# A decoder layer on one core: the token masks of the next batch are transposed at the end of an iteration of the mixture instead of ahead of the second choice's products

## The chip, the core and the metric

The kernel runs on one core of one Trainium2 chip. The metric is device time in microseconds. Three runs of the kernel before gave 1118.73, 1119.10 and 1120.71 us; their median is 1119.1 us.

## What is computed

The reference is a decoder layer with three sublayers, each followed by a residual and a layer norm: a gated linear attention, an "expert" attention with quantised products, and a mixture of experts with low-rank adapters. The change lies in the mixture. Cut to that, for 4 batches of 512 tokens of width 512:

```python
logits = xf @ gate_w.T
top_w, top_i = jax.lax.top_k(logits, TOP_K)          # 2 of 8 experts for each token
routing = jax.nn.softmax(top_w, axis=-1)
base1 = xf @ w1.T
base3 = xf @ w3.T
def expert_step(acc, p):
    A1, B1, A3, B3, A2, B2, we = p
    h1 = base1 + xf @ A1.T @ B1.T * LORA_SCALE
    h3 = base3 + xf @ A3.T @ B3.T * LORA_SCALE
    act = jax.nn.silu(h1) * h3
    out = act @ w2.T + act @ A2.T @ B2.T * LORA_SCALE
    return (acc + we[:, None] * out, None)
```

All experts share w1, w3 and w2 and differ by their adapters alone.

## The kernel before, in words

Every engine runs its own program, written out in order; semaphores join them. The mixture is a loop over 44 tiles n = 11 b + f: four batches b, and eleven tiles f of 128 hidden channels. All 512 tokens of a batch are one matmul's columns. Each float32 product is split in three (`matmul_split`, lines 218 to 220), and the two halves of an operand are made by ACT (the high part) and by DVE or POOL (the low part).

An iteration n on TensorE (PE), in its written order:

- `up_base` and `up_first` for i = 0 and 1: 12 + 3 matmuls each into the two banks of `s_ps` (base product and first choice). `up_base(n, 0)` waits for the silu of the second choice of n - 1 (`swish_ready`), `up_base(n, 1)` for that iteration's last `hid`.
- `beside(b, f, 0)`: work for other batches, if any here.
- pieces of the down product (`piece`, two tiles each) into `ring` banks 2 and 3.
- `beside(b, f, 1)`: more work for other batches.
- `second_up(n, 0)` and `second_up(n, 1)` (line 1955): 3 + 3 matmuls that turn the first choice's result in `s_ps` into the second choice's. The first waits for the silu of the first choice, the second for the product `hid` of the first choice.
- `adapters(n - 1)`: 3 + 3 matmuls into `n_ps`.

DVE's `activation(n, choice)` (lines 1532 and 1538) multiplies the silu by the weight and by the other bank; ACT's `silu_out` (L1056) makes the silu from `s_ps`; POOL's `hid_sum` (L773) adds the two choices; ACT's `hid_high` (L1062, L1066) and DVE's `hid_low` (L1543, L1546) split them for the down product and the adapters.

The next batch is prepared in eight steps, one for each half of an iteration; `prepare_phase` says which step falls where. Three batches are prepared inside the loop: the steps 4 and 5 lie in (b, f) = (0, 9), (1, 7) and (2, 9), called places one, two and three here, and the steps 6 and 7 in the iteration after each. At those steps:

- step 4, DVE: `choose_second` (L1467 to L1492, ending with `coef`), then `token_masks` (two casts into `masks`, L1510). They stand between `activation(n, 0)` and `activation(n, 1)`.
- step 4, POOL: `adapter_rows` (eight multiplications into `um_own`, L787), ahead of `hid_sum(n)`.
- step 5, PE: `masks_transposed` (eight 128x128 bf16 transposes, L2047) into a `ring` bank; it waits for `masks_ready`.
- step 5, ACT, after `hid_high(n)`: `softmax_exp` (L1020) and `mask_out` (L1042), then `up_high(n + 2)` (L991), `down_high(n + 1)` (L1000) and the silu of n + 1. DVE's `token_weights` (L1515 to L1522) follows the exponential.
- step 6, PE, in `beside(b, f, 0)` of iteration n + 1: `weights_transposed` (L2056) for two rows, into the two banks that `mask_out` and earlier steps free, then `rows_transposed` (L2037), whose banks `weight_out` on ACT (L1050) must have drained. `weight_out` stands in ACT's program behind the first silu of n + 1. Only then do the pieces of n + 1 follow.

```python
def masks_transposed(b):
    k, before = aux_slot(b, MT)
    pe.wait_ge(masks_ready, 2 * b + 2)
    pe.wait_ge(drained[k], before)
```

Of the kernel before, what the change touches and what calls it, by code (L numbers as in the profile page):

```python
# [54 lines left out]
def prepare_phase(b, f, late):  # L55

    if b == 0 and (f, late) in ((5, 1), (6, 0)):
        return f - 5
    step = 2 * (f - (5 if b == 1 else 7)) + late
    return step if b + 1 < B and (2 if b == 0 else 0) <= step <= 7 else None  # L60


def expert_beside(b, f, late):

    return {
        (0, 0, 0): (2, 1, (SW, WT0)), (0, 0, 1): (2, 1, OX[:2]), (0, 1, 0): (2, 1, OX[2:]),
        (0, 1, 1): (3, 0, (MX, MW)), (0, 2, 1): (3, 0, (RS, SS)), (0, 5, 0): (3, 0, (XT0, XT1)),
        (0, 6, 0): (3, 0, (SW,)), (0, 6, 1): (3, 0, (WT0, WT1)), (0, 7, 0): (3, 0, OX[:2]), (0, 7, 1): (3, 0, OX[2:]),
        (2, 1, 0): (3, 1, (MX, MW)), (2, 2, 0): (3, 1, (RS, SS)), (2, 3, 1): (3, 1, (XT0,)),
        (2, 4, 0): (3, 1, (SW, WT0)), (2, 4, 1): (3, 1, OX[:2]), (2, 5, 0): (3, 1, OX[2:]),  # L70
    }.get((b, f, late))
# [103 lines left out]
def aux_slot(b, item):  # L175
    return PLACES["p", b, 0, item]
# [40 lines left out]
def matmul_split(pe, out, lhs_hi, lhs_lo, rhs_hi, rhs_lo, start, stop):  # L217
    pe.matmul(out, lhs_hi, rhs_hi, start=start, stop=False)  # L218
    pe.matmul(out, lhs_lo, rhs_hi, start=False, stop=False)  # L219
    return pe.matmul(out, lhs_hi, rhs_lo, start=False, stop=stop)  # L220
# [52 lines left out]
def decoder_layer(nc, a, out):  # L273
# [5 lines left out]
    with ExitStack() as ctx:  # L279
# [152 lines left out]
        def um_of(b):  # L432
            tensor = x3_even if b == 0 else um_own
            return tensor[:, :, :].rearrange("p t (a s m) -> p t a s m", a=2, s=2)
# [1348 lines left out]
        def _(pe):  # L1783
# [77 lines left out]
            def maxima(e, which):  # L1861
                for i, item in enumerate((MX, MW)):
                    k, free, _ = expert_slot(e, which, item)
                    pe.wait_ge((x_top_ready, w_top_ready)[i][which], e + 1)
                    need(pe, drained[k], free)
                    for c in range(CHANNELS[which] // P):
                        last = pe.transpose(ring[k][:, bass.ts(c, P)], top[:, i, bass.ts(c, P)], ident[:, :])
                    last.then_inc(filled[k], 1)

            def channel_rows(e, which):  # L1870

                C = CHANNELS[which]
                for i, item in enumerate((RS, SS)):
                    k, free, _ = expert_slot(e, which, item)
                    pe.wait_ge(s_ready[which], e + 1)
                    need(pe, drained[k], free)
                    for c in range(C // P):
                        last = pe.transpose(ring[k][:, bass.ts(c, P)],
                                            tiny[:, 3 - i, c:c + 1].to_broadcast([P, P]), ident[:, :])
                    last.then_inc(filled[k], 1)  # L1880

            def transposed(e, which, i):
                pairs = CHANNELS[which] // P // 2
                for j in range(pairs):
                    pe.wait_ge(q_ready[which], (2 * e + i) * pairs + j + 1)
                    k, free, _ = expert_slot(e, which, ((XT0, XT1), (WT0, WT1))[i][j])
                    need(pe, drained[k], free)
                    half = ring[k][:, :].bitcast(BF16).rearrange("p (c t m) -> p c t m", c=2, t=TT)
                    for c in range(2):
                        for t in range(TT):  # L1890
                            last = pe.transpose(half[:, c, t, :], q[i][:, t, bass.ts(2 * j + c, P)],
                                                ident16[:, :])
                    last.then_inc(filled[k], 1)

            def weight_scales(e, which):
                k, free, _ = expert_slot(e, which, SW)
                pe.wait_ge(scale_ready[which], 2 * e + 2)
                need(pe, drained[k], free)
                for c in range(KT):
                    last = pe.transpose(ring[k][:, bass.ts(c, P)], scale[:, 1, c:c + 1].to_broadcast([P, P]),  # L1900
                                        ident[:, :])
                last.then_inc(filled[k], 1)
# [56 lines left out]
            def adapters(n):  # L1959
                b, f = divmod(n, FT)  # L1960
                pe.wait_ge(hid_lo_ready, 2 * n + 2)
                pe.wait_ge(down_lo_ready, n + 1)
                if n == 0:
                    pe.wait_ge(gated, 2 * B * TT)
                    pe.wait_ge(den_ready, B * TT)
                if f == 0 and b:
                    pe.wait_ge(z_masked, 2 * b)
                s = n % 4
                matmul_split(pe, z_ps[1][:, :], down_hi[s][:, 0:P], down_lo[s][:, 0:P],
                             second_hi[:, :], second_lo[:, :], f == 0, f == FT - 1)  # L1970
                matmul_split(pe, z_ps[0][:, :], down_hi[s][:, 0:P], down_lo[s][:, 0:P],
                             sum_hi[s][:, :], sum_lo[s][:, :], f == 0, f == FT - 1).then_inc(z_done, 1)
# [58 lines left out]
            def rows_transposed(b, pair):  # L2031
                pe.wait_ge(um_ready, 2 * b + pair + 1)
                for a in (2 * pair, 2 * pair + 1):
                    k, before = aux_slot(b, UM0 + a)
                    pe.wait_ge(drained[k], before)
                    for t in range(TT):
                        last = pe.transpose(ring[k][:, bass.ts(t, P)], um_of(b)[:, t, a // 2, a % 2, :], ident[:, :])  # L2037
                    last.then_inc(filled[k], 1)
# [5 lines that stand above are left out]
                half = ring[k][:, :].bitcast(BF16).rearrange("p (a t m) -> p a t m", a=2, t=TT)  # L2044
                for a in range(2):
                    for t in range(TT):
                        last = pe.transpose(half[:, a, t, :], masks[:, a, t, :, :].rearrange("p e r -> p (e r)"),  # L2047
                                            ident16[:, :])
                last.then_inc(filled[k], 1)
# [82 lines left out]
            def beside(b, f, late):  # L2132
                e, which, items = expert_beside(b, f, late) or (0, 0, ())
                if MX in items:
                    maxima(e, which)
                if RS in items:
                    channel_rows(e, which)
                if XT0 in items:
                    transposed(e, which, 0)
                if SW in items:  # L2140
                    weight_scales(e, which)
                if WT0 in items:
                    transposed(e, which, 1)
                if OX[0] in items:
                    linear(e, which, range(0, 2))
                if OX[2] in items:
                    linear(e, which, range(2, 4))
                step = prepare_phase(b, f, late)
                if step in (0, 1):
                    x_transposed(b + 1, step)  # L2150
                if step in (2, 3):
                    adapters_in(b + 1, step - 2)
                if step == 5:
                    masks_transposed(b + 1)
                if step == 6:
                    weights_transposed(b + 1, 0)
                    weights_transposed(b + 1, 1)
                if step in (6, 7):
                    rows_transposed(b + 1, step - 6)

            for n in range(N_TILES):
                b, f = divmod(n, FT)
                for i in range(2):
                    if n:
                        up_base(n, i)
                    up_first(n, i)
                beside(b, f, 0)
                for one in PIECES.get(n, []):
                    piece(*one)
                beside(b, f, 1)  # L2170
                second_up(n, 0)
                second_up(n, 1)
                if n:
                    adapters(n - 1)
            rest = PIECES[N_TILES]
            for one in rest[:2]:
                piece(*one)
# [71 lines left out]
```

## Time and profile before

| | |
|---|---|
| median of three runs | 1119.1 us |
| lowest, highest | 1118.73, 1120.71 us |
| span of the profiled execution | 1118.0 us |
| busy PE / weight loads / DVE | 1002.3 / 804.6 / 771.6 us |
| busy ACT / POOL | 458.0 / 471.7 us |
| mean granted TensorE clock | 0.954 of 2.4 GHz |

The profiled execution shows its span, from its first instruction to its last, and no time beside that; the median of the runs is 1.1 us above this span. Times in the trace count from the start of the span. The engine names are PE (matmul), PEld (weight load), DVE (VectorE), ACT (ScalarE), POOL (GpSimd) and SP (the queue that issues most DMAs). A row's idle time is that of the engine just ahead of it, with what ended it. The granted clock is 1.00 at 2.4 GHz and 0.50 at 1.2 GHz.

### The profile page before, as it was taken

Reading aid. Unit: us, or ns where it says so; the run is one execution under the profiler, and the core shown is the slowest. Engines: PE = TensorE matmul, PEld = TensorE weight load, DVE = VectorE, ACT = ScalarE, POOL = GpSimd, SP = SyncE. Lnnn points to the kernel's source line nnn. Section 1 sums busy time; section 2 is a strip of 40 time slices with the busy share of each in tenths; the row PEclk is TensorE's granted clock in tenths of the full one; section 3 lists DMA queues with packets and bytes.
Section 4 is the critical chain, followed back from the end, with each engine's and each line's share of the span. In section 5 each row is a group of like instructions: output and inputs, shape, how many; then the busy total and the mean of one; then the engine's idle time right before and its main releaser. Section 6 shows DMA issues by size and latency. Waiting matters only on the chain.

```text
span 1118.0 us, 13400 instructions
## 1 busy us (share of the span) xinstructions
PE 1002.3 (90%) x4880; PEld 804.6 (72%) x4888; DVE 771.6 (69%) x1153; ACT 458.0 (41%) x672; POOL 471.7 (42%) x306
## 2 busy tenths in 40 slices
PE   5899988879887988698998999989979898999995
PEld 3778766667666767576886878878767687788884
DVE  4634986888678878768656667556787546667655
ACT  4423444544454453453514433333254524333331
POOL 3332452435244525446335535344444535434450
PEclk9999999989998998898998999989999898999998
DMA  8100110120013021423222233212212411123201
GB/s 310 48 10 15 53 29 10 48 85 29 10 48 123 20 72 38 167 75 109 71 81 74 71 109 117 101 70 97 102 59 85 146 71 36 72 71 138 77 13 38
DMA packets 41329, 83.73 MB, mean 75 GB/s; under 512 B 2992, under 2 KB 14128, under 8 KB 41264
## 3 DMA queue, kind: packets, MB, share of 16 engines
q1 hardware_dynamic: 32720, 78.14, 20.0%
q10 hardware_dynamic: 8544, 4.73, 1.4%
q8 instruction: 40, 0.66, 0.2%
q14 instruction: 25, 0.20, 0.1%
HBM read 73.42 MB, written 9.44 MB: 74 GB/s over the span
## 4 chain that ended last, share of the span: by engine, by line
PE 55%; DVE 20%; issue 9%; ACT 8%; POOL 7%; DMA 1%; SPq 0%; ACTq 0%; DVEq 0%; POOLq 0%
PE ring L218 7%; PE ring L219 7%; PE ring L220 7%; PE s_ps L218 6%; PE s_ps L219 6%; PE s_ps L220 6%; PE s_ps L1955 5%; PE s_ps L1821 2%; DVE swish L1532 2%; DVE top L1361 2%; POOL hid L773 1%; PE n_ps L218 1%; PE n_ps L219 1%; PE ring L1913 1%; PE n_ps L220 1%
## 5 line engine op out<-in xcount | busy, mean ns | idle before, releaser
L761 POOL TENSOR_TENSOR up_lo<-up_raw,up_hi 128x1280 fp32r<-128x1280 f32 x44 | 131.6, 2991 | 115.0 <-ACT up_hi L991 115.0
L1056 ACT ACTIVATE swish<-s_ps 128x512 f32<-128x512 f32 x88 | 52.1, 592 | 247.5 <-PE s_ps L1955 244.9
L773 POOL TENSOR_TENSOR hid<-hid 128x512 f32<-128x512 f32 x44 | 57.5, 1307 | 216.0 <-DVE hid L1538 216.0
L1532 DVE TENSOR_TENSOR swish<-swish,weightT_even 128x512 f32<-128x512 f32 x44 | 50.9, 1157 | 94.1 <-ACT swish L1056 93.9
L218 PE MATMUL ring<-w_hi,xT_hi 128*128 128x512 f32 x256 | 105.6, 412 | 11.0 <-DVE w_lo L1228 11.0
L1532 DVE TENSOR_TENSOR swish<-swish,weightT_odd 128x512 f32<-128x512 f32 x44 | 50.5, 1148 | 92.1 <-ACT swish L1056 92.1
L219 PE MATMUL ring<-w_hi,xT_lo 128*128 128x512 f32 x256 | 104.8, 410 | 0.0
L220 PE MATMUL ring<-w_lo,xT_hi 128*128 128x512 f32 x256 | 104.5, 408 | 0.0
L766 POOL TENSOR_TENSOR down_lo<-down_raw,down_hi 128x640 fp32r<-128x640 f32 x44 | 82.6, 1877 | 9.8 <-ACT down_hi L1000 9.8
L732 POOL TENSOR_TENSOR rot_b<-qk,ropes 128x256 f32<-128x256 f32 x64 | 58.5, 935 | 48.8 <-ACT qk L874 48.8
L718 POOL TENSOR_TENSOR xT_lo<-xT_raw,xT_hi 128x512 fp32r<-128x512 f32 x16 | 20.9, 1307 | 132.8 <-ACT xT_hi L855 132.8
L218 PE MATMUL s_ps<-fT_hi_even,up_hi 128*128 128x512 f32 x176 | 70.0, 398 | 2.9 <-ACT swish L1056 2.9
L218 PE MATMUL ring<-down_hi,sum_hi 128*128 128x512 f32 x176 | 70.2, 399 | 1.7 <-DVE x_odd L1569 1.7
L219 PE MATMUL s_ps<-fT_hi_even,up_lo 128*128 128x512 f32 x176 | 69.7, 396 | 0.0
L220 PE MATMUL s_ps<-fT_lo_even,up_hi 128*128 128x512 f32 x176 | 69.5, 395 | 0.0
L220 PE MATMUL ring<-down_lo,sum_hi 128*128 128x512 f32 x176 | 68.7, 390 | 0.0
L219 PE MATMUL ring<-down_hi,sum_lo 128*128 128x512 f32 x176 | 68.6, 390 | 0.0
L218 PE MATMUL s_ps<-fT_hi_odd,up_hi 128*128 128x512 f32 x176 | 68.5, 389 | 0.0
L219 PE MATMUL s_ps<-fT_hi_odd,up_lo 128*128 128x512 f32 x176 | 68.5, 389 | 0.0
L220 PE MATMUL s_ps<-fT_lo_odd,up_hi 128*128 128x512 f32 x176 | 68.5, 389 | 0.0
L1538 DVE TENSOR_TENSOR hid<-s_ps,swish 128x512 f32<-128x512 f32 x88 | 60.9, 691 | 8.0 <-PE s_ps L220 4.9
L218 PEld LDWEIGHTS ring<-w_hi,xT_hi 128*128 128x128 f32 x256 | 51.3, 200 | 20.9 <-POOL xT_lo L718 10.3
(275 smaller groups left out, 2645.7 us busy)
## 6 DMA issues: line engine op xcount, KB each, us to landing
up_raw<-in_stream_up SPq DMA_DIRECT2D x44, 640.0 KB, 4.2
down_raw<-in_stream_down SPq DMA_DIRECT2D x44, 320.0 KB, 2.9
x_tok<-in_x SPq DMA_DIRECT2D x4, 1024.0 KB, 5.4
w_raw<-in_w SPq DMA_DIRECT2D x4, 1024.0 KB, 5.1
x_scratch<-scaled_x SPq DMA_DIRECT2D x8, 512.0 KB, 4.0
xT_raw<-in_xT ACTq DMA_DIRECT2D x14, 256.0 KB, 2.6
x_even<-x_scratch SPq DMA_DIRECT2D x3, 1024.0 KB, 7.0
w_raw<-in_wT SPq DMA_DIRECT2D x8, 256.0 KB, 7.9
```

What stands on the lines that cost most here:

```text
L218: pe.matmul(out, lhs_hi, rhs_hi, start=start, stop=False)
L219: pe.matmul(out, lhs_lo, rhs_hi, start=False, stop=False)
L220: return pe.matmul(out, lhs_hi, rhs_lo, start=False, stop=stop)
L732: pool.tensor_tensor(b4[:, :, :, two], q4[:, :, :, 1 - two], sin[:, :, two].unsqueeze(1).to_broadcast([P, H, DK // 2]), ALU.mult).then_inc ...
L761: pool.tensor_tensor(up_lo[:, n % 2, :], up_raw[:, n % 2, :], up_hi[:, n % 2, :].bitcast(F32), ALU.subtract).then_inc(up_lo_ready, 1)
L766: pool.tensor_tensor(down_lo[n % 4][:, :], down_raw[:, n % 2, :], down_hi[n % 4][:, :].bitcast(F32), ALU.subtract).then_inc(down_lo_ready, 1)
L773: pool.tensor_tensor(hid[:, 2, :], hid[:, 0, :], hid[:, 1, :], ALU.add).then_inc(sum_ready, 1)
L1056: act.activation(swish[:, choice, :], h_ps[0][:, :], ACT.Silu).then_inc(swish_ready, 1)
L1361: dve.tensor_reduce(top[:, i, 0:C], expert_tokens(e, i, which)[:, :, 0:C].rearrange("p t c -> p c t"), AX.X, ALU.max, apply_absolute_value ...
L1532: dve.tensor_tensor(swish[:, choice, :], swish[:, choice, :], weightT[b % 2][:, choice, :], ALU.mult)\
L1538: dve.tensor_tensor(hid[:, choice, :], h_ps[1][:, :], swish[:, choice, :], ALU.mult)\
L1955: last = pe.matmul(h_ps[i][:, :], l[:, s, cols], r[b % 2][:, 2 + i, :], start=False, stop=True, skip_group_check=True)
```

## The change

`masks_transposed(b + 1)` leaves `beside` and goes into a function of its own, called at the end of PE's iteration, behind `second_up` and `adapters`. Steps, waits, banks and everything on the other engines stay.

```diff
                 if step in (2, 3):
                     adapters_in(b + 1, step - 2)
-                if step == 5:
-                    masks_transposed(b + 1)
                 if step == 6:
                     weights_transposed(b + 1, 0)
                     weights_transposed(b + 1, 1)
                 if step in (6, 7):
                     rows_transposed(b + 1, step - 6)
+
+            def behind(b, f):
+                if prepare_phase(b, f, 1) == 5:
+                    masks_transposed(b + 1)
 
             for n in range(N_TILES):
                 b, f = divmod(n, FT)
@@ -2172,6 +2174,7 @@
                 second_up(n, 1)
                 if n:
                     adapters(n - 1)
+                behind(b, f)
             rest = PIECES[N_TILES]
```

On PE at place two (iteration (1, 7), n = 18; the first row is the end of its pieces, the rows with `s_ps<-umT` are `second_up`, those with `n_ps` `adapters`, and the last two open `up_base` of n = 19):

```order
 L220 MATMUL ring<-down_lo_133,sum_hi_126 128x512
-L2047 MATMUL ring<-ident_50,masks 128x128 x8
 L1955 MATMUL s_ps<-umT_hi_odd,up_hi 128x512
 L1955 MATMUL s_ps<-umT_hi_odd,up_lo 128x512
...
 L219 MATMUL n_ps<-sum_hi_155,down_lo_134 128x512
 L220 MATMUL n_ps<-sum_lo_159,down_hi_130 128x512
+L2047 MATMUL ring<-ident_50,masks 128x128 x8
 L218 MATMUL s_ps<-fT_hi_odd,up_hi 128x512
 L219 MATMUL s_ps<-fT_hi_odd,up_lo 128x512
```

The eight transposes move behind the six matmuls of `second_up` and the six of `adapters`; they now stand straight ahead of the next iteration's `up_base`. Places one and three show the same difference.

On ACT at the same place, from `hid_high` of n = 18 to the first row matrix of the next iteration (the order is the same before and after the change; `filled` and `drained` are the semaphores of the `ring` banks, `h1_ready` tells of the first bank of `s_ps`):

```order
L1062 ACTIVATE second_hi<-hid 128x512 [waits z_done,hid_ready]
L1066 ACTIVATE sum_hi_156<-hid 128x512 [waits y_ready,sum_ready]
L1020 ACT_TABLE_LOAD
L1020 ACTIVATE soft<-soft 128x4 [waits gap_ready]
L1042 ACTIVATE maskT_even<-ring 128x1024 [waits z_masked,filled0]
L991 ACTIVATE up_hi<-up_raw 128x1280 [waits h3_ready,up_loaded0]
L1000 ACTIVATE down_hi_132<-down_raw 128x640 [waits z_done,y_ready,down_loaded1]
L1056 ACT_TABLE_LOAD [waits hid_ready]
L1056 ACTIVATE swish<-s_ps 128x512 [waits h1_ready]
L1050 ACTIVATE weightT_even<-ring 128x512 [waits hid_ready,filled1]
L1033 ACTIVATE umT_hi_even<-ring 128x512 [waits filled1,h3_ready,h1_ready]
```

Nothing moved here. `z_done` at the first row is the end of `adapters(n - 1)` on PE, `sum_ready` at the second is POOL's `hid_sum(n)`.

## Rows read from the trace of the kernel before

**Rows 1.** The page's head.
```profile
span 1118.0 us, 13400 instructions
```

**Rows 2.** Waits of PE over the span: total us, times, longest.
```profile
PE ring L2047 <- DVE masks L1510: 11.2, 3, 4.6
```

**Rows 3.** Timeline of PE, place two: start, duration, then idle time with its releaser.
```profile
730.09 0.39 PE L220 MATMUL ring<-down_lo,sum_hi 128*128 128x512 f32 x1
733.78 1.03 PE L2047 MATMUL ring<-ident,masks 128*128 128x128 bf16 x8 [3.31 <-DVE masks L1510]
734.58 0.78 PE L1955 MATMUL s_ps<-umT_hi_odd,up_hi 128*128 128x512 f32 x1
...
739.76 0.40 PE L218 MATMUL s_ps<-fT_hi_odd,up_hi 128*128 128x512 f32 x1
...
746.37 0.39 PE L220 MATMUL s_ps<-umT_lo_odd,up_hi 128*128 128x512 f32 x1
746.60 1.03 PE L2056 MATMUL ring<-ident,weight 128*128 128x128 f32 x8
747.97 1.06 PE L2037 MATMUL ring<-ident,um_own 128*128 128x128 f32 x8 [0.34 <-ACT weightT_even L1050]
```

**Rows 4.** Timeline of DVE, place two.
```profile
730.23 0.69 DVE L1538 TENSOR_TENSOR hid<-s_ps,swish 128x512 f32<-128x512 f32 x1
...
732.54 1.19 DVE L1510 CAST masks<-coef 128x512 bf16<-128x512 f32 x2
736.87 0.78 DVE L1532 TENSOR_TENSOR swish<-swish,weightT_odd 128x512 f32<-128x512 f32 x1 [3.15 <-ACT swish L1056]
...
740.68 0.69 DVE L1543 TENSOR_TENSOR second_lo<-hid,second_hi 128x512 fp32r<-128x512 f32 x1 [1.11 <-ACT second_hi L1062]
```

**Rows 5.** Timeline of ACT, place two.
```profile
740.01 0.63 ACT L1062 ACTIVATE second_hi<-hid 128x512 fp32r<-128x512 f32 x1 [3.17 <-PE n_ps L220]
740.55 0.62 ACT L1066 ACTIVATE sum_hi<-hid 128x512 fp32r<-128x512 f32 x1
...
746.70 0.60 ACT L1056 ACTIVATE swish<-s_ps 128x512 f32<-128x512 f32 x1
747.23 1.08 ACT L1050 ACTIVATE weightT_even<-ring 128x512 f32<-128x512 f32 x2
```

**Rows 6.** Timeline of POOL, place two.
```profile
732.58 5.55 POOL L787 TENSOR_TENSOR um_own<-ax,coef 128x256 f32<-128x256 f32 x8 [3.84 <-DVE coef L1492]
738.45 1.28 POOL L773 TENSOR_TENSOR hid<-hid 128x512 f32<-128x512 f32 x1 [0.33 <-DVE hid L1538]
```

**Rows 7.** The tile um_own on POOL: ns of one, min/median/max, at all three places.
```profile
L787 POOL TENSOR_TENSOR um_own<-ax,coef x24: 614/621/1072, 600.5 to 938.7; 128x256 f32<-128x256 f32 x24
```

**Rows 8.** Timelines of places one (600 on) and three (934 on): POOL, ACT, PE.
```profile
600.54 5.55 POOL L787 TENSOR_TENSOR um_own<-ax,coef 128x256 f32<-128x256 f32 x8 [5.10 <-DVE coef L1492]
608.01 0.62 ACT L1066 ACTIVATE sum_hi<-hid 128x512 fp32r<-128x512 f32 x1
601.74 1.03 PE L2047 MATMUL ring<-ident,masks 128*128 128x128 bf16 x8 [4.60 <-DVE masks L1510]
...
934.24 5.55 POOL L787 TENSOR_TENSOR um_own<-ax,coef 128x256 f32<-128x256 f32 x8 [3.84 <-DVE coef L1492]
942.08 0.62 ACT L1066 ACTIVATE sum_hi<-hid 128x512 fp32r<-128x512 f32 x1
```

**Rows 9.** Stretches: length, busy time of PE, PEld, DVE, ACT, POOL, granted clock (PEclk), DMA.
```profile
733.80:739.60 5.80, 5.80 (x20) 4.75 (x21) 2.66 (x4) 0.60 (x1) 5.47 (x8) 0.50 0.00 0
816.90:820.00 3.10, 0.00 (x0) 0.00 (x0) 3.00 (x9) 0.46 (x1) 2.42 (x2) 1.00 0.00 0
820.00:826.00 6.00, 5.98 (x28) 5.00 (x29) 2.42 (x4) 1.26 (x3) 2.39 (x1) 1.00 0.47 164
839.00:842.00 3.00, 3.00 (x13) 2.56 (x14) 0.32 (x2) 0.58 (x1) 0.00 (x0) 0.50 0.08 32
887.30:893.20 5.90, 5.90 (x14) 4.64 (x15) 3.88 (x6) 3.05 (x4) 2.62 (x2) 0.50 1.01 358
```

## The prediction

> **What bounds the kernel now.** I read the page's head first: a span of 1118.0 us [rows 1], 1.1 us below the median of the runs, 1119.1 us. I work in span time and add the 1.1 us at the end. About 0.2% (2.2 us) is what a measurement of this kernel can tell from no change.
>
> Then the waits of PE: the mask transposes waited three times for DVE's casts, 11.2 us in total and 4.6 us at the longest [rows 2]. That is the wait the change aims at. What it is worth must be read from the place itself, so I took the timelines of the four engines around place two and checked the other two places against it.
>
> On PE [rows 3] the reader should see four things at place two. The last matmul of the pieces starts at 730.09 and the masks start at 733.78, after 3.31 us of nothing. Then the twelve matmuls of `second_up` and `adapters` take from 734.58 to 739.76, 5.18 us or 0.43 us each. From there to 746.37 the next `up_base` and `up_first` go at (746.37 - 739.76) / 29 = 0.228 us each. So the twelve cost 5.18 - 12 x 0.228 = 2.45 us more than they would at the later pace, and the stretch 733.8 to 739.6 shows why: a granted clock of 0.50, that is 1.2 GHz instead of 2.4, after the wait [rows 9]. Last, `rows_transposed` at 747.97 waits 0.34 us for ACT's `weightT`.
>
> That small wait is the important one. It tells that ACT arrives at this point almost together with PE. If PE comes 5 us earlier, it will wait there, unless ACT comes earlier too.
>
> **The change part by part.** Nothing is added or removed: eight transposes move at each of three places. DMAs, queues and the other engines' orders stay.
>
> *PE up to the next iteration.* Place two, step by step: the pieces are done at 730.09 + 0.23 = 730.32. `second_up` needs the first choice's `hid`, ready at 730.23 + 0.69 = 730.92 [rows 4], when its first half is about done; so it doesn't wait. Twelve matmuls at 0.228 end at 733.06. The casts are ready at 732.54 + 1.19 = 733.73, and the masks start at 733.78 as before, now after a wait of 0.7 us. They take at most the 0.8 us that they took [rows 3]; then thirty matmuls of `up_base` and `up_first` end at 734.58 + 30 x 0.228 = 741.42 instead of 746.60. `up_base` finds its inputs: the second silu can run from 731.3, and DVE makes the last `hid` in 0.78 + 0.69 us behind the casts, by 735.2. So PE is 5.2 us early at the end of `up_base`.
>
> *What is late next: ACT's drain of the weight row.* `rows_transposed` needs the bank that ACT's `weight_out` drains, and ACT does nothing but work between `sum_hi` at 740.55 and that drain at 747.23 [rows 5]: a table load, the exponential, `mask_out`, `up_high`, `down_high`, another table load, the silu. None of it moves, so PE's new start of `rows_transposed` is 747.97 minus what `sum_hi` gains.
>
> *What `sum_hi` gains.* Before, it came behind `second_hi`, which waited for `adapters` on PE [rows 5]. Now that is early, and the bound is POOL: `hid_sum` stands behind `adapter_rows`, whose eight multiplications start with `coef`, as early as before, at 732.58, and last 5.55 us; with 1.28 us for `hid_sum` [rows 6] that ends at 739.41. The gain is 740.55 - 739.41 = 1.1 us. At place one it is 608.01 - (600.54 + 5.55 + 1.28) = 0.6, at place three 942.08 - (934.24 + 5.55 + 1.28) = 1.0 us [rows 8]. Sum: 2.7 us, the upper end.
>
> *The lower end of that gain.* One of POOL's eight multiplications lasts 1.07 us against a median of 0.62 [rows 7]; the one that runs beside DVE's `swish` x weight (736.87) [rows 4, 6]. After the change the same meeting takes place earlier, and `second_lo` (740.68 before, when POOL was through [rows 4, 6]) will also fall beside `um_own`: it stands behind the two products and two additions of pieces, four instructions of some 0.7 us each [rows 4], so at about 736.6, while `um_own` ends at 738.1. `second_lo` is of the same size and kind as the multiplication that cost POOL 0.45 us, so I take 0.45 us off at each place: 2.7 - 3 x 0.45 = 1.4 us. The other end is that it costs nothing, 2.7 us. The Trainium skill, "SBUF — State Buffer" (Who interferes with whom), says that a DVE instruction with two SBUF inputs contends with a GpSimd instruction that reads SBUF. By that rule `second_lo` does stretch POOL's row and the gain is the lower end; without it the gain is the upper end, 1.3 us more. The trace agrees for `swish` x weight, at 1.07 against 0.62 us.
>
> *The clock.* PE's long wait isn't gone, it has moved: from 741.4 to about 747.3 it has the 0.8 us of `weights_transposed` to do and otherwise nothing, first for the token weights and then for ACT; the last piece alone is some 3.5 us. Before, the clock stood at 0.50 after a 3.31 us wait [rows 3, 9]. So I expect it to fall again, but behind `rows_transposed`, in the pieces and `second_up` of the next iteration, where PE had run at the full clock and without a wait. What is saved in front (2.45 us) was saved in a stretch that now ends in a wait; what is lost behind is lost for good. The price of one fall: 2.45 us at place two. The bounds come from other waits of this trace: a short stretch at 0.50, 839.0 to 842.0, costs half its length, 1.5 us; a long one, 887.3 to 893.2, 2.95 us [rows 9]. The Trainium skill, "TensorE: Matmul & The Clock Gate" (Why this matters for your kernels), warns of idle gaps between bursts of matmuls, because the clock then drops to half; it speaks against a change that only moves such a gap. By it the sum is the one below, without it rival A's. The trace agrees, with 0.50 behind the wait of place two.
>
> At place one the masks still wait some 2 us (601.74 is their old start [rows 8], the casts are no earlier, and the old 4.60 us shrinks by 12 x 0.228 = 2.7). If the clock falls there already, the slow stretch lies under the later wait. I take half a fall, 1.2 us, for place one.
>
> *Sum.* 1.2 + 2.45 + 2.45 - 1.4 = 4.7 us slower. The span becomes 1122.7 and the median **1123.8 us**. Ends: three short stretches and the full gain, 4.5 - 2.7 = +1.8 (1120.9); three long ones and the small gain, 8.85 - 1.4 = +7.5 (1126.6).
>
> **The rivals.**
>
> *A: the wait moves, but the clock holds.* Then only ACT's gain is left, 1.4 to 2.7 us: 1116.4 to 1117.7, faster. For it: at 816.9 to 820.0 PE did nothing for 3.1 us, and the clock in the next 6 us was 1.00 [rows 9]; the new wait is cut in two by `weights_transposed`. Against it: the clock fell after the 3.31 us at place two, with two more falls in rows 9, and the last piece of the new wait is no shorter than that. It decides at the first matmuls behind `rows_transposed`: spaced by 0.23 us, A; by 0.43 us, my forecast. Chance 0.13.
>
> *B: the clock falls at one of the places only*, the others being covered or spared. One fall against the same gain: 2.45 - 1.4 = +1.0 to 2.45 - 2.7 = -0.3, 1118.8 to 1120.1: no change that can be told. For it: place one, where the fall may come early. Against it: places two and three are alike to 0.1 us. Chance 0.15.
>
> *C: the wait simply goes*, as the waits of PE suggest, because `rows_transposed` finds its bank. PE would keep its 5.2 us at place two and close to that at the others, some 15 us in all: 1104. It needs ACT to be early as well, and ACT's chain from `sum_hi` to the drain has no gap to give up [rows 5]. Chance 0.03.
>
> **How the numbers follow.** My forecast gets 0.69, with 1120.9 to 1126.6 as its own range; about 0.08 of it lies below +2.2 us. Faster by over 0.2%: C and about half of A, 0.10. Within 0.2%: the other half of A, B and the low end of the forecast, 0.29. Slower: the rest, 0.61. The range from 1118.2 to 1126.2 takes in B and nearly all of the forecast, and leaves out A, C and the top end of the forecast, some 0.2.
>
> **What would show it.** Right: PE's wait for the masks drops from 11.2 us to between 3 and 4; a new wait of 3 us or more ahead of `rows_transposed`, put down to ACT's `weightT`; `sum_hi` earlier by about 0.6 us against `um_own`'s start at places two and three; the clock at 1.00 in `second_up` of the three places and at 0.50 behind `rows_transposed`. `second_lo` beside `um_own` with two POOL rows of over 1 us instead of one. Wrong: a full clock behind `rows_transposed` (A), or no wait there (C).

## The result, and the profile after

The change makes the kernel slower: 1124.56 us (median of 9 runs, 1121.39 to 1127.23) against 1120.71 us (median of 9 runs of the kernel before on the same chips). The ratio of the runs is 1.0044, with a 95% interval of 1.0030 to 1.0058, which is 4.9 us (3.4 to 6.5). The prediction had 4.7 us.

The profiled execution took 1123.47 us around a span of 1121.6 us. The spans can't be subtracted: up to place one, where the two kernels are the same, this execution is 1.9 us ahead of the one of before (`coef` starts at 598.35 us instead of 600.20). So all that follows is measured from a point that both share at each place, the start of `coef` on DVE, to a point where PE has settled again, the start of the last `second_up` matmul of the next iteration. Place two, first in the trace before, then after (timelines of DVE and PE):

```profile
732.24 0.27 DVE L1492 TENSOR_SCALAR coef<-hot 128x32 f32<-128x32 f32 x2
753.66 0.39 PE L1955 MATMUL s_ps<-umT_lo_odd,up_hi 128*128 128x512 f32 x1
```

```profile
732.47 0.27 DVE L1492 TENSOR_SCALAR coef<-hot 128x32 f32<-128x32 f32 x2
755.07 0.39 PE L1955 MATMUL s_ps<-umT_lo_odd,up_hi 128*128 128x512 f32 x1
```

That is 21.42 us before and 22.60 us after, 1.18 us more. The same two rows give 20.89 and 23.04 at place one, 21.28 and 23.43 at place three: 2.15 us more at each. The three together, 5.5 us, are the loss.

The waits of PE after (total, times, longest), against the 11.2 us of [rows 2]:

```profile
PE ring L2037 <- ACT weightT_odd L1050: 7.0, 2, 3.5
PE ring L2056 <- DVE weight L1522: 4.2, 3, 1.4
PE ring L2037 <- ACT weightT_even L1050: 3.5, 1, 3.5
PE ring L2047 <- DVE masks L1510: 2.7, 3, 1.7
```

The wait for the masks has shrunk by 8.5 us, and 14.7 us of waits stand ahead of the next iteration's transposes, where the kernel before had 0.34 us at each place ([rows 3] at place two). The timeline of PE at place two shows where:

```profile
734.02 0.62 PE L2047 MATMUL ring<-ident,masks 128*128 128x128 bf16 x8 [0.49 <-DVE masks L1510]
...
741.15 0.39 PE L220 MATMUL s_ps<-umT_lo_odd,up_hi 128*128 128x512 f32 x1
742.92 1.09 PE L2056 MATMUL ring<-ident,weight 128*128 128x128 f32 x8 [1.38 <-DVE weight L1522]
747.49 1.94 PE L2037 MATMUL ring<-ident,um_own 128*128 128x128 f32 x8 [3.48 <-ACT weightT_even L1050]
...
750.08 0.63 PE L220 MATMUL ring<-down_lo,sum_hi 128*128 128x512 f32 x1
750.51 0.63 PE L218 MATMUL ring<-down_hi,sum_hi 128*128 128x512 f32 x1
```

Counted from `coef`, the last matmul of `up_first` starts 8.68 us behind it instead of 14.13, 5.45 us earlier (the prediction had 5.2), and PE then stands in front of `weights_transposed` (1.38 us) and `rows_transposed` (3.48 us). The eight transposes behind the wait take 1.94 us against the 1.06 us of [rows 3], and the pieces are 0.43 us apart. The stretches (columns as in [rows 9], the granted clock third from the end):

```profile
599.90:607.30 7.40, 7.40 (x38) 5.95 (x38) 4.36 (x7) 1.94 (x3) 6.05 (x8) 1.00 0.56 224
613.40:618.30 4.90, 4.90 (x16) 4.22 (x17) 2.37 (x4) 1.50 (x3) 1.71 (x1) 0.50 0.44 126
734.10:741.50 7.40, 7.40 (x38) 5.88 (x38) 4.33 (x6) 2.01 (x3) 5.97 (x8) 1.00 0.00 0
747.50:751.40 3.90, 3.90 (x14) 3.42 (x15) 2.40 (x4) 1.53 (x3) 1.73 (x1) 0.50 0.27 72
950.50:956.20 5.70, 5.70 (x18) 4.84 (x19) 2.36 (x4) 1.49 (x3) 1.69 (x1) 0.50 0.49 172
```

The clock stays at 2.4 GHz (1.00) through the masks and `up_base` at places one and two, where the stretch behind the masks' wait had been at 1.2 GHz before [rows 9], and it is at 1.2 GHz (0.50) behind `rows_transposed` at all three places, for 4.9, 3.9 and 5.7 us. Part of the slow stretch lies in the wait itself, where it costs nothing: at place two the mean granted clock from 741.6 to 747.4 is 0.76.

What holds PE is the chain of ACT and, ahead of it, POOL. The rows of POOL, then of ACT, that answer to [rows 6] and [rows 5]:

```profile
732.82 6.01 POOL L787 TENSOR_TENSOR um_own<-ax,coef 128x256 f32<-128x256 f32 x8 [3.84 <-DVE coef L1492]
738.79 1.28 POOL L773 TENSOR_TENSOR hid<-hid 128x512 f32<-128x512 f32 x1
```

```profile
735.75 0.63 ACT L1062 ACTIVATE second_hi<-hid 128x512 fp32r<-128x512 f32 x1 [3.71 <-DVE hid L1538]
740.11 0.63 ACT L1066 ACTIVATE sum_hi<-hid 128x512 fp32r<-128x512 f32 x1 [3.72 <-POOL hid L773]
...
746.26 0.60 ACT L1056 ACTIVATE swish<-s_ps 128x512 f32<-128x512 f32 x1
746.75 1.08 ACT L1050 ACTIVATE weightT_even<-ring 128x512 f32<-128x512 f32 x2
```

`second_hi` is early now, and `sum_hi` waits 3.72 us for POOL, where `hid_sum` follows straight behind `um_own`. From `sum_hi` to the drain of the weight row ACT needs as long as before. `um_own` lasts 6.01 us instead of 5.55 us [rows 6], because `second_lo` now runs beside it:

```profile
736.83 0.94 DVE L1543 TENSOR_TENSOR second_lo<-hid,second_hi 128x512 fp32r<-128x512 f32 x1
```

The multiplication of POOL that starts beside it, at 737.2, is the second of the eight that lasts over 1 us (durations in ns). In the trace before only the last of the eight does:

```profile
L787 POOL TENSOR_TENSOR um_own<-ax,coef x1: 1073/1073/1073, 737.2 to 737.2; 128x256 f32<-128x256 f32 x1
```

### The profile page after: what moved, and what is told of

It is laid out like the page before. It is cut to its first block, busy times and chain, and to the rows that moved or that the text cites. A ratio compares the mean times of both kernels' runs of the same rounds, so it can differ in the third digit from the quotient of the medians.

```text
span 1121.6 us, 13408 instructions
## 1 busy us (share of the span) xinstructions
PE 1003.5 (89%) x4888; PEld 804.3 (72%) x4888; DVE 773.3 (69%) x1153; ACT 458.7 (41%) x672; POOL 474.5 (42%) x306
## 4 chain that ended last, share of the span: by engine, by line
PE 55%; DVE 16%; issue 11%; POOL 9%; ACT 7%; DMA 1%; SPq 0%; ACTq 0%; DVEq 0%; POOLq 0%
PE ring L218 7%; PE ring L219 7%; PE ring L220 7%; PE s_ps L218 6%; PE s_ps L219 6%; PE s_ps L220 6%; PE s_ps L1955 4%; PE s_ps L1821 2%; POOL hid L773 2%; POOL um_own L787 2%; PE ring L1913 2%; DVE swish L1532 1%; DVE top L1361 1%; POOL scaled_w L749 1%; PE n_ps L219 1%
## 5 line engine op out<-in xcount | busy, mean ns | idle before, releaser
L218 PE MATMUL ring<-w_hi,xT_hi 128*128 128x512 f32 x256 | 105.1, 410 | 11.2 <-DVE w_lo L1228 11.2
```

## Experiments

All change the order of the mixture alone; the first adds products that nobody reads. The theory: PE's wait has moved from the masks to the drain of the weight row, ACT's chain from `sum_hi` sets its end, POOL's `hid_sum` behind `um_own` sets `sum_hi`, and the clock that falls in the new wait is the loss.

### Keep PE busy through the new wait

```diff
+            def keep_busy(b, n):
+                one = PIECES[n][0]
+                pe.wait_ge(y_added, PIECE_NO[one] - 1)
+                for _ in range(14):
+                    pe.matmul(y_bank(*one)[:, :], fT_hi[b % 2][:, 0, 0:P], fT_hi[b % 2][:, 0, :],
+                              start=True, stop=True)
+
...
                     weights_transposed(b + 1, 1)
+                    keep_busy(b, b * FT + f)
                 if step in (6, 7):
                     rows_transposed(b + 1, step - 6)
```

> The changed kernel, with 14 extra matmuls between weights_transposed and rows_transposed at each of the three places (into the bank of the next piece, which overwrites them): PE works through most of the 3.48 us that it waited for ACT's weightT. Theory (the loss is the clock that falls in that wait): clock 1.00 behind rows_transposed, that wait under 0.5 us, rows_transposed no later than in the changed kernel, and some 2.4 us per place given back: 1.4 us faster to 1 us slower than the kernel before. Rival (the loss comes from the moved masks themselves, or from POOL's row that second_lo stretches): the extra matmuls bring nothing, 3.4 to 6.5 us slower than before, as the changed kernel is.

Measured: 1117.56 us (12 runs) against 1119.11 us (23 runs), ratio 0.9984 (0.9973 to 0.9995), 1.8 us faster than before. The rows of PE at place two and the stretch behind them:

```profile
744.92 3.45 PE L2136 MATMUL ring<-fT_hi_odd 128*128 128x512 f32 x14
748.65 1.06 PE L2037 MATMUL ring<-ident,um_own 128*128 128x128 f32 x8 [0.28 <-ACT weightT_even L1050]
```

```profile
748.70:754.40 5.70, 5.70 (x34) 4.93 (x35) 2.34 (x4) 1.70 (x4) 1.78 (x1) 1.00 0.47 165
```

The useless matmuls fill the wait, the clock stays at 1.00, and the kernel gains 6.7 us on the changed one (0.60% by the two ratios). From `coef`, `rows_transposed` starts at the same 15.02 us in both, so nothing came earlier; only the work behind it runs at the full clock. The theory holds. The rival, that the moved masks or POOL's longer row are the loss, falls: both are still there in this kernel. The gain is a little beyond the 1.4 us that I had expected at most.

### hid_sum ahead of adapter_rows on POOL

```diff
-                if prepare_phase(b, f, late) == 4:
-                    adapter_rows(b + 1)
...
                 hid_sum(n)
+                if prepare_phase(b, f, 0) == 4:
+                    adapter_rows(b + 1)
                 if n + 2 < N_TILES:
                     up_low(n + 2)
```

> The changed kernel, with POOL's hid_sum ahead of adapter_rows. Theory (hid_sum behind um_own sets sum_hi, and ACT's chain from there sets rows_transposed): sum_hi some 3 us earlier, the wait ahead of rows_transposed under 1 us, no fall of the clock behind it, 3 + 2.4 us per place, 11 to 14 us faster than the kernel before. Rival (ACT's chain is not what PE waits for, or um_own, now later, takes its place): the wait ahead of rows_transposed stays above 2 us and the time within 2 us of the changed kernel, some 3 to 6 us slower than before.

Measured: 1108.40 us (5 runs) against the same 1119.11 us, ratio 0.9900 (0.9884 to 0.9915), 11.2 us faster than before. POOL, ACT and PE at place two:

```profile
730.63 1.29 POOL L773 TENSOR_TENSOR hid<-hid 128x512 f32<-128x512 f32 x1 [5.97 <-DVE hid L1538]
731.88 5.59 POOL L787 TENSOR_TENSOR um_own<-ax,coef 128x256 f32<-128x256 f32 x8
```

```profile
731.96 0.63 ACT L1066 ACTIVATE sum_hi<-hid 128x512 fp32r<-128x512 f32 x1 [0.74 <-POOL hid L773]
```

```profile
739.35 1.06 PE L2037 MATMUL ring<-ident,um_own 128*128 128x128 f32 x8 [1.68 <-ACT weightT_even L1050]
```

`coef` is at 728.16 here, so `sum_hi` comes 3.80 us behind it instead of 7.64, and `rows_transposed` 11.19 instead of 15.02: both 3.8 us earlier. POOL's order sets `sum_hi`, and `sum_hi` sets the end of PE's wait. The wait left, 1.68 us, is longer than the 1 us that I had expected at most, but the clock holds behind it: the eight transposes take 1.06 us, as before the change.

### softmax_exp and mask_out ahead of hid_high on ACT

```diff
-                if step == 5:
-                    softmax_exp(b + 1)
-                    mask_out(b + 1)
...
                 silu_out(n, 1)
+                if prepare_phase(b, f, 1) == 5:
+                    softmax_exp(b + 1)
+                    mask_out(b + 1)
                 hid_high(n)
```

> The changed kernel, with softmax_exp and mask_out ahead of hid_high on ACT and POOL's order as it was. Theory (ACT's chain from sum_hi to the drain of the weight row sets rows_transposed): the table load, the exponential and mask_out leave the chain, some 2.4 us, so rows_transposed starts 12.6 us after coef instead of 15.0, and the wait ahead of it shrinks from 3.5 us (plus 1.4 us for the token weights) to some 2 to 3.5 us in all. If the clock still falls, only the 2.4 us per place come off, some 2 to 3 us faster than the kernel before; if it holds, some 2.4 us more per place, 9 to 10 us faster. Rival (POOL's row alone sets it, ACT has slack): as the changed kernel, 3.4 to 6.5 us slower than before.

Measured: 1114.67 us (6 runs) against 1118.67 us (11 runs of the kernel before on this run's chip), ratio 0.9956 (0.9942 to 0.9971), 4.9 us faster than before. `sum_hi` stays at 7.63 us behind `coef`, where POOL's `hid_sum` puts it, and `rows_transposed` starts 12.59 us behind it at place two: the 2.4 us that left the chain. The result lies between the two cases of the theory, and the trace tells why: the clock held at place two and fell at the others. At place one PE waited 3.44 us for the token weights, for a reason of its own (POOL, then DVE):

```profile
611.27 2.91 POOL L761 TENSOR_TENSOR up_lo<-up_raw,up_hi 128x1280 fp32r<-128x1280 f32 x1 [1.90 <-ACT up_hi L991]
```

```profile
611.68 2.51 DVE L1522 TENSOR_TENSOR weight<-soft,weight 128x4 f32<-128x4 f32 x1
```

Four elements in each lane took 2.51 us, until POOL's `up_lo` was through. At the other two places of this run the same instruction takes 0.16 us.

### Both moves, with the change and without it

The edits are those of the last two sections taken together, on the changed kernel and on the kernel before.

> The changed kernel, with hid_sum ahead of adapter_rows on POOL and softmax_exp and mask_out ahead of hid_high on ACT. Theory: ACT's chain is another 2.5 us shorter, so PE meets at most about 1 us of wait ahead of rows_transposed and keeps the clock: 12 to 16 us faster than the kernel before, 0 to 3 us better than the POOL move alone. Rival (the chain is not the bound): as the changed kernel, 3 to 6 us slower than before.

> The kernel before (masks ahead of second_up), with the same two moves on POOL and ACT. Theory: PE is held by its wait for the masks, 11.2 us, and by the clock behind it, so an earlier chain finds no one waiting: within 1.5 us of the kernel before. Rival (the two moves bring the time by themselves, and where the masks stand does not matter): 11 to 16 us faster, as with the change.

With the change: 1100.17 us (4 runs), ratio 0.9828 (0.9810 to 0.9847), 19.2 us faster than the kernel before, and the best of this study. Without it, on the kernel before: 1116.60 us (12 runs), ratio 0.9973 (0.9957 to 0.9989), 3.0 us faster. So the moved masks, a loss alone, are worth 16.4 us by these medians once the chain behind them is out of the way.

The first result lies beyond my range: I had put it at 12 to 16 us, and 0 to 3 us better than the POOL move alone; by the medians it is 8.2 us better. Of that, 4.0 us lie at the three places (the table below), where the wait of 1.68 us that the POOL move had left falls to 0.34. The rest lies outside them: in the trace of the POOL move, PE takes 1.7 us longer than before from the end of place two to `coef` of place three, with a fall of the clock at 811 us that the trace of before doesn't have; what the remaining 2.5 us are, with four and five runs to compare, is not shown.

Place two with both, ACT and PE:

```profile
722.51 1.28 ACT L1020 ACT_TABLE_LOAD   x1
...
724.71 1.02 ACT L1042 ACTIVATE maskT_even<-ring 128x1024 bf16<-128x1024 bf16 x1 [0.70 <-PE ring L2047]
...
726.74 0.64 ACT L1066 ACTIVATE sum_hi<-hid 128x512 fp32r<-128x512 f32 x1 [0.48 <-POOL hid L773]
```

```profile
731.40 1.03 PE L2056 MATMUL ring<-ident,weight 128*128 128x128 f32 x8
732.78 1.06 PE L2037 MATMUL ring<-ident,um_own 128*128 128x128 f32 x8 [0.34 <-POOL um_own L787]
```

The table load, the exponential and the mask copy fit into time in which ACT used to wait, `weights_transposed` finds its inputs, and 0.34 us are left ahead of `rows_transposed`. Without the change PE still waits for the masks (waits of PE):

```profile
PE ring L2047 <- DVE masks L1510: 9.9, 3, 4.1
```

I had expected that kernel within 1.5 us of the one before, and it was 3.0 us faster. Of that, 1.3 us are the shorter wait for the masks, 9.9 against 11.2 us [rows 2]: `um_own` no longer runs beside the casts, and the masks start 1.12 us behind `coef` at place two, against 1.54 us. The rest lies in the clock behind that wait. At places two and three it is back at 1.00 early; at place two before, it was at 0.50 up to 739.6 [rows 9], and here:

```profile
733.90:737.10 3.20, 3.20 (x14) 2.72 (x15) 0.12 (x1) 0.73 (x2) 0.00 (x0) 0.51 0.00 0
737.30:739.60 2.30, 2.30 (x12) 1.90 (x11) 2.26 (x4) 2.29 (x4) 1.12 (x1) 1.00 0.00 0
```

Whether the two moves brought that or chance did (see the last section), no run separates.

All places together, in us from `coef` to the last `second_up` matmul of the next iteration (rows as shown first, read in each trace):

| | one | two | three | sum of the differences | measured by ratio |
|---|---|---|---|---|---|
| before | 20.89 | 21.42 | 21.28 | | |
| after | 23.04 | 22.60 | 23.43 | +5.5 | +4.9 |
| PE kept busy | 20.70 | 20.71 | 20.71 | -1.5 | -1.8 |
| ACT move | 20.87 | 18.30 | 19.80 | -4.6 | -4.9 |
| POOL move | 16.87 | 16.87 | 16.88 | -13.0 | -11.2 |
| both moves | 15.52 | 15.53 | 15.53 | -17.0 | -19.2 |
| both, without the change | 20.72 | 19.71 | 19.87 | -3.3 | -3.0 |

The three places account for every result to within 2.2 us. Where the clock holds, the three places agree to 0.01 us or so; where it falls, they differ by up to about 1 us. Outside the places the executions differ as well: up to `coef` of place one the kernels are the same, and it starts between 596.32 and 601.84 us in the seven traces.

## Why the prediction was right

*PE comes early, and waits for ACT's drain.* Right. The masks' wait fell to 2.7 us, a little further than the 3 to 4 that I had said, and the new last wait was 3.48 us at each place, put down to `weightT`. One sign that I took for it is no sign. I read the 0.34 us ahead of `rows_transposed` in the kernel before as showing that ACT arrives there almost together with PE. With both moves and without the change, ACT idles 2.36 us ahead of the same drain, waiting for `weights_transposed`, and PE still waits 0.34 us (place one, ACT, then PE):

```profile
615.26 1.09 ACT L1050 ACTIVATE weightT_odd<-ring 128x512 f32<-128x512 f32 x2 [2.36 <-PE ring L2056]
616.01 1.06 PE L2037 MATMUL ring<-ident,um_own 128*128 128x128 f32 x8 [0.34 <-ACT weightT_odd L1050]
```

What carried the forecast was the other ground, that ACT's chain from `sum_hi` to the drain has no gap.

*The gain of `sum_hi`: 1.4 us with POOL's row stretched, 2.7 without.* Right at the lower end. From `coef`, `rows_transposed` starts 15.01 to 15.02 us after the change, against 15.21, 15.73 and 15.60: 0.20, 0.71 and 0.58 us earlier, 1.5 in all. The stretch I took as 0.45 us measured 0.46 (6.01 against 5.55 us). The Trainium skill ("SBUF — State Buffer", Who interferes with whom) says that a DVE instruction with two SBUF inputs contends with a GpSimd instruction that reads SBUF. The trace agrees, with 1.07 us for the multiplication beside `second_lo` here, and with the 2.51 us of the four-element row in the kernel with the ACT move.

*The clock falls behind `rows_transposed`.* Right at all three places. The kernel with PE kept busy starts `rows_transposed` at the same time and reaches the last `second_up` matmul 5.68 or 5.69 us later, as the kernel before does; after the change it takes 8.03, 7.58 and 8.41 us. So a fall costs 2.35, 1.89 and 2.73 us, 7.0 in all, where I had 1.2 + 2.45 + 2.45 = 6.1. That is about half of the 4.9, 3.9 and 5.7 us that PE spent at 1.2 GHz behind `rows_transposed`.

*Place one at half a fall* is the term that was mis-sized. I let the 2 us wait for the masks there take the clock early, under cover of the later wait. That wait was 1.74 us, the clock behind it was 1.00, and the fall came behind `rows_transposed` as elsewhere: 2.35 us. At place two a fall was cheaper than I took, 1.89 against 2.45 us. At place three it cost 2.73 against 2.45. The places sum to 5.5 us against the 4.7 of the prediction. That 4.7 and the measured 4.9 us (3.4 to 6.5) lie so close is luck in part: the three errors, +1.15, -0.56 and +0.28 us, partly cancel.

*Rivals.* A, that the clock holds, did not come true after the change; the kernel with PE kept busy shows what it would have brought, a gain of 1.8 us, within A's 1.4 to 2.7. B needs one fall; there were three. C needs a drain in time; it came true only after POOL and ACT had been reordered.

## What to carry to other kernels

Before counting a wait that is taken from an engine as gain, follow that engine to its next wait on another engine's chain; what it wins in between is lost there. A fall of the clock behind the last wait of the stretch costs in full, here 1.9 to 2.7 us, while a fall ahead of a wait is mostly covered by it: without the fall and the long wait in front, `rows_transposed` came only 0.2 to 0.7 us earlier. Don't drop such a change for being slower alone: here it cost 4.9 us by itself, and together with two moves that shorten the chain it took part in a gain of 19.2 us.

## What was not expected of the hardware

The length of a wait didn't tell whether the clock falls. In the kernel with the ACT move, PE waited 1.97 us ahead of `rows_transposed` at places two and three (first and third row, the waits; second and fourth, what follows); the clock held behind the one and fell behind the other:

```profile
744.40:746.40 2.00, 0.03 (x2) 0.04 (x1) 0.61 (x1) 1.99 (x4) 2.00 (x2) 1.00 0.00 0
746.50:750.50 4.00, 4.00 (x24) 3.42 (x24) 2.21 (x4) 1.33 (x3) 1.66 (x1) 1.00 0.32 97
940.90:942.90 2.00, 0.03 (x2) 0.04 (x1) 0.61 (x1) 1.99 (x4) 2.00 (x2) 0.93 0.00 0
942.90:946.00 3.10, 3.10 (x12) 2.81 (x13) 2.22 (x4) 1.53 (x3) 1.74 (x1) 0.50 0.12 23
```

The 3.1 us wait of [rows 9] went without a fall, too. The same wait, in code that no edit touches, stands in all seven traces with 3.16 or 3.17 us. The clock is at 1.00 for 6 us behind it before and after the change, and it is at 0.50 within 2 us in the other five kernels. Here are the stretches behind it after the change and with PE kept busy:

```profile
821.40:827.40 6.00, 5.96 (x28) 5.00 (x29) 2.44 (x4) 1.26 (x3) 2.39 (x1) 1.00 0.48 164
820.70:823.70 3.00, 3.00 (x9) 2.56 (x10) 1.22 (x2) 0.77 (x2) 1.39 (x1) 0.50 0.88 290
```

So whether the clock falls behind one wait can differ between executions of the same instructions, and one trace shows one outcome. In the loop of the mixture, the shortest wait with a fall in it or right behind it is the 1.97 us above, and the longest without one 3.17 us. A fall cost 1.9 to 2.7 us at the three places after the change.
